# A two-layer cross-attention and FFN kernel: fill order, the lag of the transposed scores, Pool work in pieces, and FFN inputs quantised early

**Profile.** How to read it: one execution, slowest core, us unless ns; L and a number is a source line. 1 busy time by engine, 2 the same in 40 slices (tenths; PEclk the granted TensorE clock), 3 DMA queues, 4 the chain that set the end, 5 groups by cost and what they waited for, 6 DMA issues and landing times.

```text
span 213.4 us, 2775 instructions; the slowest of 8 cores (211.3 to 213.4 us)
## 1 busy us (share of the span) xinstructions
PE 146.6 (69%) x956; PEld 89.3 (42%) x956; DVE 140.8 (66%) x269; ACT 70.5 (33%) x137; POOL 54.4 (25%) x51
## 2 busy tenths in 40 slices
PE   6876479469697864288979959697455977738402
PEld 6754245124232533156865546475332323413200
DVE  2279799968954238805989989794859575281371
ACT  2042111235465454063122211224112576464201
POOL 4352697789315706000010000100100000030030
PEclk9999955555555899769999999999885579685965
DMA  5785991000000000000010000012011000000101
GB/s 143 238 241 114 250 245 39 2 2 3 3 0 5 0 0 0 0 0 3 0 49 25 0 5 0 0 49 83 15 37 42 3 1 4 2 2 5 49 2 49
DMA packets 13089, 9.11 MB, mean 43 GB/s; under 512 B 2065, under 2 KB 12433, under 8 KB 13074
## 3 DMA queue, kind: packets, MB, share of 16 engines
q1 hardware_dynamic: 10176, 5.97, 10.2%
q10 hardware_dynamic: 2898, 2.95, 5.9%
HBM read 5.18 MB, written 0.52 MB: 27 GB/s over the span
## 4 chain that ended last, share of the span: by engine, by line
DVE 40%; issue 35%; PE 15%; POOL 8%; ACT 1%; DVEq 0%; POOLq 0%; ACTq 0%
DVE negmax L909 6%; PE banks L247 4%; PE banks L412 3%; DVE m_parts L921 2%; DVE wf L66 2%; DVE wf L63 2%; DVE w_amax L889 2%; DVE grid L67 2%; DVE small L60 2%; DVE y L869 2%; PE banks L241 2%; PE banks L305 2%; DVE nat_up L965 2%; POOL wf L773 2%; POOL w_grid L775 2%
## 5 line engine op out<-in xcount | busy, mean ns | idle before, releaser
L909 DVE TENSOR_REDUCE negmax<-banks 128x2 f32<-128x512 f32 x64 | 39.7, 682 | 9.6 <-PE banks L269 9.6
L619 ACT ACTIVATE probs<-banks 128x512 f32<-128x512 f32 x64 | 34.3, 599 | 27.4 <-PE banks L286 27.4
L305 PE MATMUL banks<-probs,v_aug 128*32 128x256 f32 x256 | 24.3, 513 | 8.8 <-ACT probs L619 5.1
L247 PE MATMUL banks<-w_gu,f_qT 128*128 128x352 f32 x64 | 21.4, 482 | 0.7 <-ACT f_qT L567 0.7
L286 PE MATMUL banks<-q_stack,k_stack 50*128 50x256 f16 x128 | 16.2, 356 | 5.5 <-DVE negmax L909 3.6
L269 PE MATMUL banks<-k_stack,q_stack 48*128 48x256 f16 x128 | 15.9, 353 | 5.4 <-DVE negmax L909 4.3
L305 PEld LDWEIGHTS banks<-probs,v_aug 128*32 128x32 f32 x256 | 9.0, 133 | 18.9 <-issue 17.3
L247 PEld LDWEIGHTS banks<-w_gu,f_qT 128*128 128x128 f32 x64 | 12.3, 199 | 6.6 <-ACT f_qT L567 0.9
L754 POOL TENSOR_TENSOR rstd_L<-var_eps_L,minus_half 128x2 f32<-128x2 f32 x2 | 1.4, 694 | 51.4 <-DVE var_eps_L L859 51.4
L773 POOL TENSOR_TENSOR wf<-wf 128x1536 f32<-128x1536 f32 x3 | 10.3, 3433 | 11.1 <-DVE wf L901 11.1
L247 PE MATMUL banks<-w_dn,w_quantized 128*128 128x256 f32 x48 | 11.2, 384 | 2.4 <-ACT w_quantized L567 2.4
(11 more groups left out here) (115 smaller groups left out, 257.1 us busy)
## 6 DMA issues: line engine op xcount, KB each, us to landing
k_stack<-k_parts SPq DMA_DIRECT2D x24, 64.0 KB, 2.4
q_stack<-q_parts SPq DMA_DIRECT2D x24, 64.0 KB, 2.4
nat_gate<-in_L_ffn_w_down ACTq DMA_DIRECT2D x1, 704.0 KB, 9.8
nat_gate<-in_L_ffn_w_gate SPq DMA_DIRECT2D x1, 640.0 KB, 9.1
nat_up<-in_L_ffn_w_up SPq DMA_DIRECT2D x1, 640.0 KB, 9.8
xr<-in_x SPq DMA_DIRECT2D x2, 256.0 KB, 5.9
out<-y SPq DMA_DIRECT2D x2, 256.0 KB, 2.2
ctxT<-in_ctx ACTq DMA_DIRECT2D x2, 192.0 KB, 6.2
```

The lines of the kernel that those rows point to most:

```text
L247: last = nc.tensor.matmul(dst, a(c), b(c), start=(c == chunks[0]), stop=(c == chunks[-1]))
L305: last = nc.tensor.matmul(bank(O_BANK)[j * HB:(j + 1) * HB, (g % 2) * N:(g % 2 + 1) * N], v_aug[l][b][:, c, h, :], probs[:, h % 8, c * N:( ...
L619: read(nc.scalar.activation(probs[:, h % 8, :], bank_of(name), ACT.Exp, scale=SCALE), name)
L909: read(nc.vector.tensor_reduce(negmax[l][b][:, :, j, p], bank_of(name).rearrange("p (t k) -> p t k", t=T), AX_X, ALU.max, negate=True), name)
```

**Timings so far.**

- time, median of 2 runs: 218.57 us (217.13 to 220.0)
- the profiled execution: 215.18 us, span of its slowest core 213.4 us
- spans of the 8 cores: 211.3 to 213.4 us, mean granted TensorE clock 0.794 to 0.832
- PE busy: 146.6 us (69%)
- DVE busy: 140.8 us (66%)
- ACT busy: 70.5 us (33%)
- POOL busy: 54.4 us (25%)
- chain that ended last: DVE 40%, issue 35%, PE 15%, POOL 8%

**Task.**

```python
x = x + L0_xattn(layernorm(x), ctx, q_w, q_b, kv_w, kv_b, proj_w, proj_b)  # 16 heads of 16
x = x + L0_ffn(layernorm(x), w_gate, w_up, w_down)                        # FP4 blocks of 16
x = x + L1_xattn(layernorm(x), ctx, mask, Wq, Wkv)                        # no projection
x = x + L1_ffn(layernorm(x), ternary_weight, bias, act_scale)             # 8-bit integers

def fp4_quant_dequant(x):                     # inputs and weights of L0_ffn
    scale = max(|block of 16|) / 6
    return GRID[searchsorted(MID, |x / scale|)] * sign(x) * scale
def L0_ffn(x):
    return fp4(silu(fp4(x) @ fp4(w_gate).T) * (fp4(x) @ fp4(w_up).T)) @ fp4(w_down).T
```

**Modification.** The fills of the first attention's stacks are issued between the large loads and not behind them, four of them by ScalarE's queue, and the later loads move to the sync engine. LAG goes from 7 to 8, and the transpose of the maxima and the product with the values come one step later. Each Pool operation over a whole weight matrix becomes four over a quarter. The two batches' FFN inputs are quantised before the first hidden product, into buffers of their own. Batch 0's final transposes, product and result move behind batch 1's last attention step. TensorE gets 64 more 128-column products ("keep_busy") around the start of the second attention.

```diff
-LAG = 7
+LAG = 8
+PIECES = 4
-        f0, f1 = wf0, wf1
+        f0, f1 = [sb(f"f{n}", [P, I]) for n in (0, 1)]
...
# TensorE, weight_t
-                pe.wait_ge(sem("w_q_ready"), n + 1)
+                pe.wait_ge(sem("w_q_ready"), (n + 1) * PIECES)
...
# TensorE, attend
-                if n % HALF == 0 and 0 < n <= B * NP:
+                if n % HALF == 1 and HALF < n <= B * NP + 1:
                     u = n // HALF - 1
                     max_t(l, u // 2, u % 2)
...
-                if m % 2 == 0 and 2 <= m <= B * NP:
-                    values(l, (m - 2) // NP, (m - 2) % NP // 2)
+                if m % 2 == 1 and 3 <= m <= B * NP + 1:
+                    values(l, (m - 3) // NP, (m - 3) % NP // 2)
...
+            def keep_busy(times):
+                for n in range(times):
+                    nc.tensor.matmul(bank(O_BANK)[:, 0:P], ident16[:, :], ident16[:, :], start=True, stop=True)
...
# TensorE, start (before: features k0b, transpose y[b], features q0b, for each batch)
+            transpose32("PX0", y[0])
+            features("k00", w_kv0, ctxT[0], (CK + 1, CK))
...
+            features("q00", w_q0, yT[0], (P, P))
...
+            transpose32("PX1", y[1])
+            features("k01", w_kv0, ctxT[1], (CK + 1, CK))
             attend(0, 0)
             attend(0, 1)
+            wait_read(pe, "PX1")
+            features("q01", w_q0, yT[1], (P, P))
...
# TensorE, from the end of the first attention to the FFN
-            for n in range(21, 24):
+            for n in range(22, 26):
                 attend(0, n)
             weight(1)
+            o_rows(0, 1)
+            project(1)
             gate_up(0)
             weight_t(2, 0, 0)
             gate_or_up("G", 0, 0, 0)
             weight_t(2, 0, 1)
             gate_or_up("U", 0, 0, 0)
-            o_rows(0, 1)
...
-            project(1)
             tokens("v11", ctxT[1], w_kv1, (CK, CK), C)
-            features("k10", w_kv1, ctxT[0], (CK, CK))
+            gates_ups(1, 0)
             hidden_t(0, 0)
             down(0, 0)
-            gates_ups(1, 0)
...
             down(1, 0)
+            features("k10", w_kv1, ctxT[0], (CK, CK))
...
# TensorE, second attention
             down(1, 1)
+            pe.wait_ge(sem("o_bank_read"), 4)
+            keep_busy(24)
             attend(1, 0)
+            keep_busy(8)
             attend(1, 1)
             query1(1)
             attend(1, 2)
             query1_features(1)
-            for n in range(3, 18):
+            for n in range(3, 7):
+                keep_busy(8)
+                attend(1, n)
+            for n in range(7, 19):
                 attend(1, n)
             o_rows(1, 0)
-            for n in range(18, 21):
-                attend(1, n)
-            integers_t(0)
-            attend(1, 21)
-            linear(0)
-            for n in range(22, 24):
+            for n in range(19, 26):
                 attend(1, n)
             o_rows(1, 1)
+            integers_t(0)
+            linear(0)
             integers_t(1)
             linear(1)
...
# the sync engine
             load("gate", ...)
+            fill_stack("k", 0, 0)
+            fill_stack("q", 0, 0)      # rows of part 0 go out from ScalarE's queue
             load("up", ...)
-            for b in batches:
-                for w in "kq":
-                    fill_stack(w, 0, b)
+            fill_stack("k", 0, 1)
+            fill_stack("q", 0, 1)
+            load("kv1", ...)           # this and the nine below came from ScalarE's queue
+            load("down", ...)
+            load("pj", ...)
+            load("pb", ...)
+            load_max(0, 0, 0)
+            load("q1", ...)
...
+            load_max(0, 0, 1)
...
# Pool, weight
-                nc.gpsimd.tensor_tensor(b3(wf0[:, :]), b3(src), w_inv[n][:, :].unsqueeze(2).to_broadcast(
-                    [P, IC * C // BLK, BLK]), ALU.mult).then_inc(sem("w_xn_ready"), 1)
+                for i in range(PIECES):
+                    nc.gpsimd.tensor_tensor(b3(piece(wf0, i)), b3(piece(src, i)), rep(blocks(w_inv[n], i)), ALU.mult
+                                            ).then_inc(sem("w_xn_ready"), 1)
...
+                for i in range(PIECES):
+                    nc.gpsimd.tensor_tensor(piece(wf0, i), piece(wf0, i), piece(wf1, i), ALU.add
+                                            ).then_inc(sem("w_rounded"), 1)
+                for i in range(PIECES):
+                    pool.wait_ge(sem("w_rounded"), n * PIECES + i + 1)
+                    nc.gpsimd.tensor_tensor(piece(w_grid, i), piece(wf0, i), piece(wf1, i), ALU.subtract
+                                            ).then_inc(sem("w_grid_ready"), 1)
...
# Pool, order: the stacks' memsets ahead of both inverse_deviation("P", b)
             for b in batches:
                 nc.gpsimd.memset(stack["k"][b][:, :, :].bitcast(F32), MSC_PAIR).then_inc(sem(f"ones_set{b}"), 1)
-                inverse_deviation("P", b)
             for l in (0, 1):
                 for b in batches:
                     nc.gpsimd.memset(v_aug[l][b][:, :, :, D:HB], 0.0).then_inc(sem("v_aug_zeroed"), 1)
+                inverse_deviation("P", l)
...
-            weight(2, "down")
-            inverse_deviation("F", 0)
+            weight(2, "down", lambda: inverse_deviation("F", 0))
             weight_products(2)
...
# VectorE, end of the first attention and FFN
+            for n in range(8, 16):
                 maxima(0, n)
             weight_scale(2, "down")
-            for n in range(12, 16):
-                maxima(0, n)
-            weight_step(2)
             outputs(0, 0)
             add_projection(0)
+            weight_step(2)
+            outputs(0, 1)
             quantize_input(0)          # no longer waits for w_grid_ready
...
-            hidden(0, 0, 0)
-            outputs(0, 1)
-            hidden(0, 1, 0)
+            add_projection(1)
+            quantize_input(1)
+            for c in range(2):
+                hidden(0, c, 0)
             quantize_hidden(0, 0)
-            add_projection(1)
-            parts_lo("k", 1, 0)
-            quantize_input(1)
-            add_down(0, 0)
             for c in range(2):
                 hidden(1, c, 0)
             quantize_hidden(1, 0)
+            add_down(0, 0)
...
             query1(0)
+            parts_lo("k", 1, 0)
...
             outputs(1, 0)
             integers(0)
-            result(0)
             outputs(1, 1)
             integers(1)
+            result(0)
             result(1)
```

More of the change, by code:

```diff
@@ L408, in stack_ready @@
                     pe.wait_ge(sem(f"{w}{l}_stack{b}"), 96)
+            def keep_busy(times):
+                for n in range(times):
+                    nc.tensor.matmul(bank(O_BANK)[:, 0:P], ident16[:, :], ident16[:, :], start=True, stop=True)
             pe.wait_ge(sem("ident_ready"), 2)
-            for n in range(64):
-                nc.tensor.matmul(bank(O_BANK)[:, 0:P], ident16[:, :], ident16[:, :], start=True, stop=True)
+            keep_busy(64)
             pe.wait_ge(sem("ctx_ones"), B)
@@ L414, in _ @@
             pe.wait_ge(sem("loaded_kv0"), 32)
-            for b in batches:
[L416 to L422, removed]
+            pe.wait_ge(sem("loaded_ctx0"), 16)
+            pe.wait_ge(sem("P_y0"), T)
@@ L423, in _ @@
+            transpose32("PX0", y[0])
+            features("k00", w_kv0, ctxT[0], (CK + 1, CK))
+            pe.wait_ge(sem("loaded_q0"), 16)
+            wait_read(pe, "PX0")
+            features("q00", w_q0, yT[0], (P, P))
+            pe.wait_ge(sem("P_y1"), T)
+            transpose32("PX1", y[1])
+            pe.wait_ge(sem("loaded_ctx1"), 16)
+            features("k01", w_kv0, ctxT[1], (CK + 1, CK))
             attend(0, 0)
             attend(0, 1)
+            wait_read(pe, "PX1")
+            features("q01", w_q0, yT[1], (P, P))
@@ L425, in _ @@
+            attend(0, 2)
             tokens("v00", ctxT[0], w_kv0, (CK + 1, CK), C)
-            attend(0, 2)
             attend(0, 3)
             tokens("v01", ctxT[1], w_kv0, (CK + 1, CK), C)
-            attend(0, 4)
-            attend(0, 5)
+            for n in range(4, 9):
+                attend(0, n)
             pe.wait_ge(sem("loaded_kv1"), 16)
             tokens("v10", ctxT[0], w_kv1, (CK, CK), C)
-            for n in range(6, 11):
+            for n in range(9, 13):
                 attend(0, n)
-            for n, p, k in ((11, 0, 0), (12, 0, 1), (13, 1, 0), (14, 1, 1)):
+            for n, p, k in ((13, 0, 0), (14, 0, 1), (15, 1, 0), (16, 1, 1)):
@@ L436, in _ @@
                 weight_t(0, p, k)
                 attend(0, n)
-            attend(0, 15)
-            attend(0, 16)
             attend(0, 17)
+            attend(0, 18)
             o_rows(0, 0)
-            for n in range(18, 21):
+            for n in range(19, 22):
                 attend(0, n)
             project(0)
-            for n in range(21, 24):
+            for n in range(22, 26):
                 attend(0, n)
             weight(1)
+            o_rows(0, 1)
```

(104 more changed lines are left out.)

**After the run.** The edit saved 9.3% of the run time.

The changed kernel took 196.91 us (median of 11 runs, 195.77 to 199.47) beside 217.29 us of the kernel before (10 runs). The ratio is 0.9067, 95% interval 0.9038 to 0.9096: 20.4 us less, inside the forecast range of 190 to 207.

The account below looks back on a forecast made before the run. No one engine was taken to bound the kernel; the chain passes between VectorE and TensorE. Stage gains 3 + 3 + 6 + 2 + 5 = 19 us take 218.6 to 199.6, stated as 199, range 190 to 207.

Parts of the forecast that it names:

- First attention, 6 us forecast: First attention: Pool operations in quarters give about 3 us, earlier stack fills and later transposed maxima about 3.
- Pool's pieces: First attention: quarter-matrix Pool operations give back most of some 7 us of VectorE stretches, half on the path: about 3.
- earlier fills and the later maxima: First attention: earlier stack fills and one step more before the transposed maxima give about 3 us, the fills themselves little.
- half clock up to 66 us: First attention: TensorE busy 18.95 of 21.4 us later on, at half its clock; no gain of its own stated.
- FFN, 7 less 1 forecast: FFN: filling VectorE's idle time gives about 7 us, less 1 for Pool's last weight work.
- The hole before the first hidden product: FFN: VectorE idle 6.27 us, now filled by batch 1's outputs, projection and quantised input; about 7 with the rest.
- the 1 us for Pool's late work: FFN: Pool's last weight work starts behind the projection and can hold TensorE's transposes, costing 1 us.
- Second attention, 2 forecast: Second attention: TensorE kept at work should hold its clock, VectorE takes over as the limit; about 2 us.
- End, 5 forecast: End: batch 0's integers wait (3.04 us), product and wait around it (about 2) go behind the last pairs: about 5.
- The rival: Whole kernel: TensorE at half clock, added products cost 5.6 us, Pool stalls FFN some 6: about 225 us; slower 0.03.

**Why the prediction was right in its total, and which of its parts missed.**

The forecast was 199 us and faster; the kernel took 196.9 of 217.3. The total held, and what it was made of held only in part. That the total came so near is partly luck: with everything that the forecast priced in place, and only the product with the values back where it stood, the kernel took 212.2 us, 4 to 5 us less than before and not 19. The largest piece of the gain had no term in the sum, and the terms that had one are not independent of it.

**The main cause.** Of 20.4 us, about 15 hang on the software pipeline of the attention: the lag of 8 pairs together with the transposed maxima and the product with the values one step later. With these three put back alone the kernel took 211.5 us, with only the product put back about 212 us, with only lag and maxima put back 203.5 us. The mechanism: TensorE takes its instructions in order, and the product with the values stood right behind the transposed scores whose exp it reads. With the product alone put back it waited 1.0 to 1.5 us for ScalarE four times in the last 12 us of these products, and the scores of the next pair waited behind it, so ScalarE ran dry in turn, for 0.6 us twice and once, with transposes also in between, for 3.4. One pair further on, the exp is done. On the median core TensorE's idle time before this product fell from 9.2 to 2.9 us; it was 12.1 us with the product alone put back, 11.1 with all three, and 2.9 with only lag and maxima put back. Its clock rose as well: the mean granted clock went from 0.79 to 0.83 up to 0.85 to 0.86, and between the last maxima and the last copy of the values, where TensorE had half clock for 3 to 10 us before, it has the full clock on all eight cores. The 15 us are both. With all three put back, one run of 212.4 us has three cores at clocks of 0.847 to 0.857 with spans of 202.0 to 204.4 us, and three at 0.787 to 0.789 with 208.6 to 210.6; the changed kernel's cores have 192.6 to 195.4 at 0.849 to 0.860. Read so, about 9 us are waiting, at the same clock, and about 6 more on the slowest cores come with the lower clock. This is an estimate from spans and not a separate experiment.

The Trainium skill, "TensorE: Matmul & The Clock Gate", section "What's actually happening", says that a monitor sets TensorE's clock by how busy it has lately been. The traces agree in direction: with VectorE's step on the third matrix put ahead of the outputs, TensorE was busy 1.40 of the 4 us from 64 to 68 us, and the next window has 0.50; in the changed kernel it was busy 3.75 of 4 us from 48 to 52 us, at 0.50, and the next window has 0.97.

**First attention, 6 us forecast (3 for Pool's pieces, 3 for earlier fills and the later maxima): 6.5 measured, for other reasons.** This is the step that failed. The forecast never priced the new place of the product with the values; the profile had it, in the 5.1 and 3.3 us that the product waited for the exp and for the copy of its bank. With product, lag and maxima put back this stage lost 4.7 of its 6.5 us, and 4.2 with the product alone. The pieces, taken away alone, moved the stage's end by 0.3 us in place of the forecast's 3; they cost 1.7 us over the whole kernel, with an interval that touches zero. The earlier fills were not tried alone, but the first two sets of four maxima were ready within 0.4 us of before (their last operation began at 31.5 and 41.8 us on the median core, against 31.9 and 41.5) and the last two clearly earlier (51.5 and 58.8 against 53.4 and 64.3 us): the stage's gain lies in its second half. The forecast's picture of half clock up to 66 us was that of the slowest core alone; the seven others of the kernel before had the full clock at 48 to 50 us and lost it again for 7 to 10 us at 55 to 56.

**FFN, 7 less 1 forecast: 1.3 measured.** The hole before the first hidden product was filled as forecast: from the start of the last step of batch 0's input quantisation to the end of the FFN the median core needed 54.0 us in place of 60.3. But from the attention's end to that step it needed 12.4 in place of 7.6. The mis-sized term is the 1 us for Pool's late work: the stretch grew by 4.8. About 3.6 of that are the six wide operations of that quantisation, 7.2 us where they took 3.6 with Pool idle; the other 1.2 are the net of the step on the third matrix and batch 1's outputs, which now come first, and of the y operations, which took 3.20 us and now take 0.73. The wait was another than the forecast named, too: it had Pool hold up TensorE's transposes, and TensorE's list of waits shows none for Pool's weight work, while VectorE's operations were stretched. Putting that step before the outputs did end the stretch and yet made the kernel 2.1 us slower, as VectorE then waited for Pool while TensorE waited for VectorE.

**Second attention, 2 forecast: 2.2 measured.** The size held, the reason did not: TensorE kept at work was to hold its clock, and on all eight cores the clock fell to half all the same, between 143 and 155 us, for 10 to 17 us in the stage (17 to 20 before). With the 64 added products in place and the product with the values put back the stage took 31.9 us, as before the change (32.0). The added products were not taken out alone; they cost little where they stand, 1.50 us for the first 24, while VectorE was in the normalisation.

**End, 5 forecast: 7.5 measured.** The order of the tail put back alone cost 4.5 us, with TensorE idle 3.8 us for the integers; that is the forecast's term. The other 2 to 3 us belong to the pipeline: with lag, maxima and values back, the stage took 14.1 us, with only the values back 17.8, and 11.2 in the changed kernel.

**The rival** that TensorE stays at half clock, the added products lie on the path and Pool stalls the FFN came true in its last part only, and there through VectorE, at 4.8 us in place of 6.

**What to carry to other kernels.**

In an engine that runs in order, look at each consumer that stands right behind its producer's round trip through another engine, and price the wait also by what is queued behind it: moving the consumer one step later was worth 15 us here, 8 with the shorter lag, with a wait list that showed only 8.8. A deeper lag won nothing until the consumer stood later, so try the two together. After a forecast holds, put its unpriced parts back one by one: here they carried most of the gain. Before moving work into a hole of one engine, look who shares its memory port at that time, and read stages on all cores, since the slowest one may have a clock history of its own.

**What the runs showed of the hardware.**

VectorE operations on SBUF and Pool operations on SBUF hold each other up for whole instructions. Beside Pool's whole matrices (3.4 us each) a 0.69 us operation took 3.60 and a 0.43 us one 2.90; beside quarters they took 1.04 to 1.36 and 1.10. Pool pays too: its four quarters took 3.85 us where VectorE left them alone and 5.11 against VectorE. The maxima, which read PSUM and reduce, took 682 ns before and 681 ns after, and the reduction over SBUF ahead of those operations took 0.69 us beside Pool's quarters and 0.69 with Pool idle. The Trainium skill, "SBUF — State Buffer", section "Who interferes with whom", has this as an exclusive lock that is held for a whole instruction, taken by VectorE's operations with two SBUF inputs and by its two-port modes, and never by a reduction; the traces agree, as far as the numbers above go.

Cutting a Pool operation into four cost about 0.14 us for each further instruction: (3.85 - 3.43) / 3.
